# A recommendation tower on one core: Gram units in halves, partition-major row numbers, and another order of the first loads

**Trace summary.** One profiled execution on the slowest core, in us unless ns is written; L12 is line 12 of the kernel. 1 busy time (PEld: TensorE's weight loads), 2 busy tenths in 40 slices (PEclk: granted clock), 3 DMA queues, 4 the chain that ended last, 5 costly groups with the idle time before them and its releaser, 6 DMA issues.

```text
span 397.8 us, 13502 instructions
## 1 busy us (share of the span) xinstructions
PE 339.9 (85%) x6176; PEld 312.0 (78%) x6176; DVE 226.6 (57%) x155; ACT 171.1 (43%) x231; POOL 251.1 (63%) x263
## 2 busy tenths in 40 slices
PE   0747488799979999999999979998999899997565
PEld 0747487689969998989898968897898889896364
DVE  2849673789157943795378615892479436731110
ACT  2336444255514643464355533462346434544021
POOL 5778777777777777777777777777777772000000
PEclk9996879799999999999999999999999999999969
DMA  7987955555337662654276424843286424100300
GB/s 160 222 219 163 298 145 97 150 136 115 82 92 164 119 116 56 193 121 122 56 168 137 112 72 141 144 103 98 57 198 115 113 57 139 43 3 3 110 19 0
DMA packets 40260, 46.33 MB, mean 116 GB/s; under 512 B 21418, under 2 KB 33194, under 8 KB 40204
## 3 DMA queue, kind: packets, MB, share of 16 engines
q1 hardware_dynamic: 25876, 27.29, 30.1%
q0 software_dynamic: 8192, 16.79, 16.7%
q10 hardware_dynamic: 6136, 1.39, 1.7%
HBM read 38.36 MB, written 7.09 MB: 114 GB/s over the span
## 4 chain that ended last, share of the span: by engine, by line
PE 71%; DVE 11%; DMA 8%; issue 5%; ACT 2%; SPq 2%; DVEq 0%
PE look_ps L485 31%; PE gram_ps L511 13%; PE mlp_ps L529 12%; DVE onehot L404 9%; DMA rows<-in_tbl 7%; PE mlp_ps L537 6%; PE turn_ps L495 6%; PE mlp_ps L544 1%; DMA bounce<-products 1%; ACT table_hi L296 1%; ACT vecs L296 1%; SPq L206 1%; DVE table_lo L393 1%; SPq L177 1%; DMA dots<-bounce 0%
## 5 line engine op out<-in xcount | busy, mean ns | idle before, releaser
L275 POOL DMA_INDIRECT rows<-in_tbl,ids_sb x256 | 250.2, 977 | 79.5 <-issue 76.6
L404 DVE TENSOR_TENSOR onehot<-ids_wide,row_ps 125x2048 fp32r<-125x2048 int32 x80 | 180.5, 2283 | 50.3 <-PE look_ps L485 46.7
L485 PE MATMUL look_ps<-onehot,table_hi 125*128 125x256 f32 x640 | 171.0, 303 | 28.4 <-DVE onehot L404 17.9
L485 PE MATMUL look_ps<-onehot,table_lo 125*128 125x256 f32 x640 | 163.9, 293 | 0.3 <-issue 0.3
L485 PEld LDWEIGHTS look_ps<-onehot,table_hi 125*128 125x128 f32 x640 | 129.0, 202 | 35.6 <-issue 30.7
L485 PEld LDWEIGHTS look_ps<-onehot,table_lo 125*128 125x128 f32 x640 | 129.2, 202 | 0.3
L296 ACT ACTIVATE vecs<-look_ps 128x256 f32<-128x256 f32 x80 | 53.7, 696 | 112.7 <-PE look_ps L485 50.2
L296 ACT ACTIVATE vecs<-turn_ps 128x512 f32<-128x512 f32 x64 | 80.5, 1258 | 24.5 <-PE turn_ps L495 24.3
L511 PE MATMUL gram_ps<-vecs 128*27 128x27 f32 x4096 | 54.2, 193 | 13.9 <-issue 9.7
L414 DVE COPY products<-gram_ps 128x432 f32<-128x432 f32 x32 | 19.4, 606 | 79.9 <-PE gram_ps L511 79.9
L511 PEld LDWEIGHTS gram_ps<-vecs 128*27 128x27 f32 x4096 | 44.5, 104 | 24.5 <-issue 15.6
(11 more groups left out here) (28 smaller groups left out, 80.1 us busy)
## 6 DMA issues: line engine op xcount, KB each, us to landing
ids_wide<-in_ids_t SPq DMA_DIRECT2D x40, 256.0 KB
bounce<-products SPq DMA_DIRECT2D x8, 864.0 KB, 4.2
rows<-in_tbl,ids_sb POOLq DMA_INDIRECT x256
rows<-in_tbl SPq DMA_DIRECT2D x6, 448.0 KB
products<-in_tbl SPq DMA_DIRECT2D x4, 448.0 KB
dots<-bounce SPq DMA_DIRECT2D x48, 26.0 KB
dots<-bounce ACTq DMA_DIRECT2D x48, 26.0 KB
dots<-in_dense_t SPq DMA_DIRECT2D x8, 128.0 KB
```

The costliest lines, as they stand in the source:

```text
L275: nc.gpsimd.indirect_dma_start(out=rows[:, buffer, at, :], out_offset=None, in_=table[f], in_offset=bass.IndirectOffsetOnAxis(ap=ids_sb[:, ...
L404: nc.vector.tensor_tensor(onehot[:, x % ONEHOTS], ids_wide[0:TP, w % IDS_BUFFERS, x % IDS_BATCH, :].unsqueeze(1).to_broadcast([TP, M, NS]) ...
L485: last = nc.tensor.matmul(look_ps[x % 2][:], part[:, x, m, :], onehot[:, x % ONEHOTS, m, :], start=(m == 0 and part is table_hi), stop=(m ...
```

**Timings so far.**

- time, median of 3 runs (lowest, highest): 397.65 us (397.6, 399.42)
- profiled execution, its span: 399.58 us, 397.8 us
- PE busy: 339.9 us (85%)
- POOL busy: 251.1 us (63%)
- DVE busy: 226.6 us (57%)
- ACT busy: 171.1 us (43%)
- stage 0 to 57 us: PE busy, granted clock, DMA share: 31.48 us, 0.88, 0.84
- stage 139 to 181 us: PE busy, granted clock, DMA share: 41.35 us, 1.00, 0.50

**Computes.**

```python
e = jnp.stack([tbl_0[ids[:, 0]], ..., tbl_25[ids[:, 25]]], axis=1)   # 2048 x 26 x 128
sd = jnp.einsum('bfd,bd->bf', e, dense)
ss = jnp.einsum('bfd,bgd->bfg', e, e)
z = jnp.concatenate([dense, sd, ss[:, iu, ju]], axis=1)              # iu, ju: f < g
h = jnp.concatenate([z, dense], axis=1)                              # 2048 x 607
h = jnp.maximum(h @ W_top1 + b_top1, 0.0)                            # 607 x 512
h = jnp.maximum(h @ W_top2 + b_top2, 0.0)                            # 512 x 256
y = h @ W_top3                                                       # 256 x 1
```

**Patch.** A Gram unit is issued in two halves of 32 samples, and between two halves stands a quarter of layer 1 of the pair before, four transposes, or half a look-up of the next pair. ScalarE's copies of the transposes and its relu of layer 1 follow the new order. The row numbers for the gathers come from the host with the partition first, so that each partition reads one piece; W_top3 and the two biases come packed in one array, in the same way. The load of the later tiles' row numbers is issued one place earlier, and the loads of tables 4, 6 and 8 are issued ahead of a load of broadcast row numbers that they followed before.

```diff
@@ -44,7 +44,7 @@
     UNITS = GS // GROUPS_PER_UNIT
     KT = 4
     C1, C2 = N1 // P, N2 // P
-    WEIGHT_DMAS = KT + 1 + 4
+    WEIGHT_DMAS = KT + 1 + 2
 
     gathered = [f for f in range(F) if f not in ON_CHIP]
...
@@ -209,32 +207,30 @@
                 sp.wait_ge(y_moved, i + 1)
                 sp.dma_start(out_of[i], y[:, i % 2].rearrange("o (j h g) -> o j h g", j=4, h=TILES)).then_inc(out_written[i % 2], DMA)
 
-            sp.dma_start(ids_sb[:, 0:1], ids_of[:, 0:1]).then_inc(ids_landed[0], DMA)
+            sp.dma_start(ids_sb[:, 0:1], ids_p[:, 0:1]).then_inc(ids_landed[0], DMA)
             load_table(0)
             load_ids_wide(0)
             load_table(1)
             load_table(2)
+            sp.dma_start(ids_sb[:, 1:], ids_p[:, 1:]).then_inc(ids_landed[1], DMA)
             load_ids_wide(1)
-            sp.dma_start(ids_sb[:, 1:], ids_of[:, 1:]).then_inc(ids_landed[1], DMA)
             load_table(3)
             load_ids_wide(2)
+            load_table(4)
+            load_ids_wide(3)
             load_dense(0)
-            load_ids_wide(3)
-            load_table(4)
             load_table(5)
+            load_table(6)
             load_ids_wide(4)
-            load_table(6)
             load_table(7)
+            load_table(8)
             load_ids_wide(5)
-            load_table(8)
             load_table(9)
             for k in (KT, KT - 1, 0, 1, 2):
                 sp.dma_start(w1[k], w1_rows[k]).then_inc(weights_landed, DMA)
             load_ids_wide(6)
+            sp.dma_start(vectors[:], small).then_inc(weights_landed, DMA)
             sp.dma_start(w2[:], W2.rearrange("(c p) n -> p c n", p=P)).then_inc(weights_landed, DMA)
-            sp.dma_start(w3[:], W3.rearrange("(c p) o -> p (c o)", p=P), allow_slow_non_contiguous=True).then_inc(weights_landed, DMA)
-            sp.dma_start(bias1[:], b1.rearrange("(c p) -> p c", p=P), allow_slow_non_contiguous=True).then_inc(weights_landed, DMA)
-            sp.dma_start(bias2[:], b2.rearrange("(c p) -> p c", p=P), allow_slow_non_contiguous=True).then_inc(weights_landed, DMA)
             load_ids_wide(7)
             load_dense(1)
 
@@ -366,13 +362,13 @@
                         split(i - 1)
                     elif x >= 7:
                         turn(i, x - 5)
+                turn(i, 5)
                 if i:
                     relu1(i - 1, 0)
-                turn(i, 5)
                 turn(i, 6)
+                turn(i, 7)
                 if i:
                     relu1(i - 1, 1)
-                turn(i, 7)
                 if i == 0:
                     act.wait_ge(w1_summed, 1)
                     for k in (KT - 1, 0, 1, 2):
@@ -473,18 +469,20 @@
 
         @block.tensor
         def _(pe):
-            def look_up(i, x):
+            def look_up(i, x, part_of=(0, M)):
                 n = i * X + x
-                if i == 0:
-                    pe.wait_ge(table_lo_ready, x + 1)
-                pe.wait_ge(onehot_ready, n + 1)
-                if n >= 2:
-                    pe.wait_ge(looked_moved, n - 1)
-                for m in range(M):
+                if part_of[0] == 0:
+                    if i == 0:
+                        pe.wait_ge(table_lo_ready, x + 1)
+                    pe.wait_ge(onehot_ready, n + 1)
+                    if n >= 2:
+                        pe.wait_ge(looked_moved, n - 1)
+                for m in range(*part_of):
                     for part in (table_hi, table_lo):
                         last = nc.tensor.matmul(look_ps[x % 2][:], part[:, x, m, :], onehot[:, x % ONEHOTS, m, :],
                                                 start=(m == 0 and part is table_hi), stop=(m == M - 1 and part is table_lo))
-                last.then_inc(looked_up, 1)
+                if part_of[1] == M:
+                    last.then_inc(looked_up, 1)
 
             def turn(i, t):
                 c = i * ROW_CHUNKS + t
@@ -495,22 +493,23 @@
                     last = nc.tensor.transpose(turn_ps[:, at, :], rows[:, c % ROW_BUFFERS, at, :], ident[:])
                 last.then_inc(turned, 1)
 
-            def gram(i, u):
+            def gram(i, u, half):
                 n = i * UNITS + u
-                if u == 0:
+                if u == 0 and half == 0:
                     pe.wait_ge(looked_moved, (i + 1) * X)
                     pe.wait_ge(dense_placed, i + 1)
-                if u % (UNITS // TILES) == 0:
+                if u % (UNITS // TILES) == 0 and half == 0:
                     pe.wait_ge(turned_moved, i * FILLS + (u // (UNITS // TILES) + 1) * CHUNKS)
-                if n >= 2:
+                if n >= 2 and half == 0:
                     pe.wait_ge(gram_moved, n - 1)
-                for g in range(GROUPS_PER_UNIT):
+                for g in range(half * GROUPS_PER_UNIT // 2, (half + 1) * GROUPS_PER_UNIT // 2):
                     for j in range(4):
                         at = u * GROUPS_PER_UNIT + g
                         s = at // HALF * P + j * HALF + at % HALF
                         last = nc.tensor.matmul(gram_ps[n % 2][j * QUAD:j * QUAD + V, g, 0:V],
                                                 vecs[:, s, :], vecs[:, s, :], start=True, stop=True)
-                last.then_inc(gram_ready, 1)
+                if half:
+                    last.then_inc(gram_ready, 1)
 
             terms = [(w, d, k) for w, d in ((w1_hi, dots_hi), (w1_lo, dots_hi), (w1_hi, dots_lo))
                      for k in (KT - 1, 0, 1, 2)]
@@ -571,23 +570,24 @@
                 turn(i, 4)
                 if i:
                     layer1(i - 1, 0)
-                gram(i, 0)
+                gram(i, 0, 0)
+                turn(i, 5)
                 if i:
                     layer1(i - 1, 1)
-                turn(i, 5)
+                gram(i, 0, 1)
                 if i:
                     layer1(i - 1, 2)
-                gram(i, 1)
                 turn(i, 6)
+                gram(i, 1, 0)
                 if i:
                     layer1(i - 1, 3)
                 turn(i, 7)
-                if i + 1 < PAIRS:
-                    look_up(i + 1, 0)
-                gram(i, 2)
-                if i + 1 < PAIRS:
-                    look_up(i + 1, 1)
-                gram(i, 3)
+                gram(i, 1, 1)
+                for u in (2, 3):
+                    for half in (0, 1):
+                        if i + 1 < PAIRS:
+                            look_up(i + 1, u - 2, (half * M // 2, (half + 1) * M // 2))
+                        gram(i, u, half)
             for m in range(C2):
                 layer2(PAIRS - 2, m)
             layer3(PAIRS - 2)
@@ -604,12 +604,15 @@
 
     nc = bacc.Bacc("TRN2", target_bir_lowering=False, num_devices=1)
 
-    inputs["ids_t"] = np.asarray(inputs["ids"]).T[list(ON_CHIP)]
+    ids = np.asarray(inputs.pop("ids"))
+    inputs["ids_t"] = ids.T[list(ON_CHIP)]
+    inputs["ids_p"] = ids.reshape(-1, P, ids.shape[1]).transpose(1, 0, 2)
+    inputs["small"] = np.concatenate([np.asarray(inputs.pop(name)).reshape(-1, P).T for name in ("W_top3", "b_top1", "b_top2")], axis=1)
     dense = np.asarray(inputs.pop("r_dense_features"))
...
```

More of the change, by code:

```diff
@@ L29, in slot_blocks, with dlrm_tower @@
     return blocks
-def dlrm_tower(nc, table, dense_t, ids, ids_t, w1_rows, b1, W2, b2, W3, out):
+def dlrm_tower(nc, table, dense_t, ids_p, ids_t, w1_rows, W2, small, out):
     fp32, fp32r, int32 = mybir.dt.float32, mybir.dt.float32r, mybir.dt.int32
     ALU, ACT = mybir.AluOpType, mybir.ActivationFunctionType
-    B, F = ids.shape
+    B, F = out.shape[0], len(table)
     D = dense_t.shape[1]
@@ L88, in dlrm_tower @@
         w2 = sb("w2", [P, C1, N2])
-        w3 = sb("w3", [P, C2])
-        bias1 = sb("bias1", [P, C1])
-        bias2 = sb("bias2", [P, C2])
+        vectors = sb("vectors", [P, C2 + C1 + C2])
+        w3, bias1, bias2 = vectors[:, 0:C2], vectors[:, C2:C2 + C1], vectors[:, C2 + C1:]
         ident = sb("ident", [P, P])
@@ L166, in _ @@
         def _(sp):
-            ids_of = ids.rearrange("(t p) f -> p t f", p=P)
             out_of = out.rearrange("(i h j g) o -> i o j h g", h=TILES, j=4, g=HALF)
@@ L611 @@
     W1 = np.asarray(inputs.pop("W_top1"))
-    B, F = inputs["ids"].shape
+    B, F = ids.shape
     D = dense.shape[1]
@@ L631 @@
     out = nc.dram_tensor("out_y", (B, 1), mybir.dt.float32, kind="ExternalOutput").ap()
-    dlrm_tower(nc, [aps[f"tbl_{f}"] for f in range(F)], aps["dense_t"], aps["ids"], aps["ids_t"],
-               aps["w1_rows"], aps["b_top1"], aps["W_top2"], aps["b_top2"], aps["W_top3"], out)
+    dlrm_tower(nc, [aps[f"tbl_{f}"] for f in range(F)], aps["dense_t"], aps["ids_p"], aps["ids_t"],
+               aps["w1_rows"], aps["W_top2"], aps["small"], out)
     return run_bass_kernel_spmd(nc, [arrays], core_ids=[0]).results[0]["out_y"]
```

**Forecast.** TensorE, busy for 85% of the span, was taken as the bound, with time moving only where it waits: 397.65 - 4.4 - 1.5 - 5.2 = 386.5 us, plus about 3 us lost at the DMA engines: 389.5 us, range 383.5 to 396.5.

**Effect.** The edit saved 3.7% of the run time.

The changed kernel takes 382.9 us (median of 4 runs, 382.15 to 383.65), the kernel before 397.62 us beside it: a ratio of 0.9625, 95% interval 0.9584 to 0.9666, so 14.7 us less. The profiled executions differ by 16.0 us in span (397.8 and 381.8 us).

What follows compares the result with a forecast made beforehand.

Steps and rivals of the forecast that it cites:

- both sources of the gain: Where TensorE waits: the start-up, 4.4 and 1.5 us less about 3 us, and its issue gaps, 5.2 us.
- four tenths of the 12.9 us of issue gaps: TensorE's issue waits, 9.7 us before Gram matmuls and 3.2 us before look-ups: shorter bursts take 5.2 us off.
- a net 2.9 us: Start-up: 4.4 us from load order and 1.5 us from layouts, less about 3 us lost at the DMA engines.
- 4.4 for the new order of the loads: Start-up chain: tables asked for ahead of row-number loads that wait for one-hots, 2 x 2.21 = 4.4 us off.
- 1.5 for the new layouts of the row numbers and biases: Start-up load queue: fewer, longer pieces ahead of a table load that held it 6.61 us; 1.5 us, an estimate.
- less 3 because the DMA engines are full: Start-up: part of the gain lost where the DMA engines are the limit, about 3 us, giving 389.5 us.
- the two one-hots that table loads waited for: Start-up: table loads stood behind row-number loads waiting for one-hots, at 15.98 us and again at 32.94 us; 2 x 2.21 us.
- The rival of the prediction: Issue gaps stay at 12.9 us and table loads land no earlier: about 397.5 us; chance of within 0.5% 0.14.

**Why the prediction was wrong.**

It forecast 389.5 us, range 383.5 to 396.5; the kernel took 382.9 us. The direction was right, and both sources of the gain were named; the gain was 14.7 us instead of 8.15, since both were sized too small and a third part was not foreseen. In the profiled executions the last matmul came 15.9 us earlier: 5.6 us up to the first Gram matmul, 1.3 us from there to the first layer 1, and 9.0 us in seven Gram stages. A Gram stage is the stretch of a pair from the first matmul of layer 1 to the first of layer 2, in which all its Gram units lie. An issue gap is idle time of TensorE in which it waited for nothing that the profile shows.

- **Main cause of the outcome: TensorE's instructions come in blocks of 256, and a whole Gram unit uses one up in about 1.75 us, while block transfers began 3.3 us apart at the closest.** The instruction queue moved 49 packets of 16 KB, and TensorE's trace has 12,531 instructions. With the halves alone on the old loads the kernel took 391.47 us, 0.979 of the kernel before, and the first six Gram stages fell from 121.7 to 112.5 us. With whole units on the new loads it took 392.26 us, and the stages stayed at 121.9 us; with the units doubled on the same loads it took 419.77 us, and they rose to 144.8 us. All 14 gaps of over 0.35 us that follow a block's landing stand at one place in a block in the trace of before.
- **The step that failed on the Gram side:** the prediction had the mechanism, shorter bursts that let the instruction stream catch up, and took four tenths of the 12.9 us of issue gaps before Gram matmuls and look-ups as the gain, 5.2 us. No row stood behind the four tenths. The seven Gram stages became 9.0 us shorter. The 12.9 us were also the wrong sum to take a share of: a gap falls on whichever instruction opens the next block, so 1.9 us stood before transposes and 1.2 us before layer 1 and were left out, while nearly all the 3.2 us before look-ups belonged to the start-up. From the first layer 1 to the seventh the issue gaps went from 8.5 to 2.5 us, seven tenths.
- **The step that failed in the start-up:** a net 2.9 us was put on it, 4.4 for the new order of the loads, 1.5 for the new layouts of the row numbers and biases, less 3 because the DMA engines are full. The first Gram matmul came 5.6 us earlier, so hardly any of the 3 us taken off for the DMA engines showed. By that mark the layouts alone brought 3.0 us instead of 1.5, as they freed the load queue from a hold of 6.61 us. The order, added to them with whole Gram units, brought 3.5 us instead of 4.4: of the two one-hots that table loads waited for, one left the chain of waits; the other now stands ahead of the load of the dense features, which ScalarE waited for until 25.65 us, and that new place the prediction did not price. Each mark is of one execution: the four kernels with all the new loads, but for one in which other instructions delayed the first look-up, reached it at 48.92 to 50.67 us, the two with the old loads at 56.25 and 56.75 us. How the order and the layouts share the gain in time is not settled; with all the new loads and whole units the kernel took 0.980 of the time before, with the layouts alone 0.988, with intervals that overlap.
- **What was not forecast at all:** 1.3 us between the first Gram matmul and the first layer 1. The changed kernel kept a granted clock of 1.00 there, while the kernel before had 0.91 on average. The stretch from 74 to 81 us in both traces (the granted clock is the third number from the end); the kernel before, then the changed one:

```profile
...
74.00:81.00 7.00, 6.12 (x31) 5.83 (x30) 5.89 (x5) 1.15 (x3) 5.17 (x7) 0.53 0.73 198
...
```

```profile
...
74.00:81.00 7.00, 6.32 (x49) 5.67 (x48) 7.00 (x5) 3.44 (x4) 5.42 (x6) 1.00 0.82 165
...
```

  In the kernel before a look-up of 16 matmuls took 3.80 us on the chain where the granted clock was 0.50 (76.7 to 81.0 us), the lower of the two levels (1.2 GHz), and 2.18 us where it was back at the higher. But the change did not bring this by itself: with the new loads and whole units the stretch between the two marks took 40.7 us at 0.92, against 39.35 us before and 38.0 us in the changed kernel. Over all the kernels run, the two at 1.00 took 38.0 and 38.8 us and the six at 0.88 to 0.96 took 39.4 to 41.5 us. That this 1.3 us is the clock is read from the traces and not shown by a run of its own.
- **The rival of the prediction** (the gaps follow from late fetches, not from burst length, and the loads land no earlier; 397.5 us) was half right in its mechanism: the gaps are late fetches. But the burst decides how often one is late. Where the block ends fall has a part in it: with the changed kernel's stream shifted by half a block, through 128 instructions spread over the first look-ups, it took 385.8 us, and the Gram stages gave back 3.5 of the 9.0 us. Whole units were not tried at another cut, so how much of the 9.0 us is the burst and how much the cut stays open.

**What to carry to other kernels.**

Where many short instructions stand together, look for issue gaps that follow a packet on the instruction queue, and count them by place in time, not by the operation they strike. If they recur every 256 instructions, put long matmuls between halves of the burst: the work stays the same. At the start, a load that waits for a compute result should stand behind those that the next step needs, and many small pieces ahead of a table can cost the queue more than their bytes: here 1,920 pieces of 104 bytes were made into 128 long ones, and the table load behind them held its queue for 0.78 us instead of 6.61 us.

**What the runs showed of the hardware.**

A block was not usable at once: TensorE went on 1.18 to 1.55 us after its transfer ended in the 14 gaps of before, and 1.25 to 1.61 us in the 10 of after that lie at the same place in a block; a transfer itself took about 1.0 us (0.9 to 1.5 us). Waits that are already met are not free: with 128 such instructions in front, the first look-up came 10.7 us later, and the trace shows them from 8.5 to 22.1 us, one every 0.11 us.
